# A graph network on one core: one comparison for five low one-hot tiles, column numbers in PSUM

## The diff under test

In the adjacency stage the five low tiles of a group are made by one `tensor_tensor` comparison, behind the group's five key tiles; the column numbers that it compares with are copied once as float32 into PSUM. The first four key tiles wait for their own buffer, the fifth for `s_low_free`, which TensorE's last visit of a group raises. TensorE waits for `s_low` ahead of each group. In the edge stage the column numbers move from SBUF to PSUM. Several stages now share the semaphores `s_step`, `s_asked` and `s_rooted`.

```diff
+        lanes = ctx.enter_context(nc.psum_tensor("adja_lanes", [P, P], F32))
...
+            v.tensor_copy(lanes[:, :], m.cols[:, 0:P]).then_inc(s_lanes, 1)
+            take(dve, s_lanes)
             with dve.Fori(0, NW // 2) as w2:
                 for i in range(2):
                     lo, hi = bounds(dve, w2 * 2 + i)
                     with dve.Fori(lo, hi, WU) as t:
                         for j in range(WU):
-                            take(dve, s_hot_free)
-                            v.tensor_scalar(hot_low[:, j, :], m.cols[:, 0:P], m.low[:, bass.ds(t + j, 1)], None,
-                                            ALU.is_equal)
+                            if j < WU - 1:
+                                take(dve, s_hot_free)
+                            else:
+                                take(dve, s_low_free)
                             v.tensor_scalar(hot_key[:, j, :], m.cols[:, :], m.key[:, bass.ds(t + j, 1)],
                                             m.first[:, bass.ds(w2 * 2 + i, 1)],
                                             ALU.subtract, ALU.is_equal).then_inc(s_hot, 1)
+                        v.tensor_tensor(hot_low[:, :, :], lanes[:, :].unsqueeze(1).to_broadcast([P, WU, P]),
+                                        m.low[:, bass.ds(t, WU)].unsqueeze(2).to_broadcast([P, WU, P]),
+                                        ALU.is_equal).then_inc(s_low, 1)
...
             def tile(i, j, first):
+                if j == 0:
+                    take(pe, s_low)
                 take(pe, s_hot)
...
-                last.then_inc(s_hot_free, 1)
-
-            pe.sem_inc(s_hot_free, WU)
+                last.then_inc(s_low_free if j == WU - 1 else s_hot_free, 1)
+
+            pe.sem_inc(s_hot_free, WU - 1)
+            pe.sem_inc(s_low_free, 1)
...
+        lanes = ctx.enter_context(nc.psum_tensor("edge_lanes", [P, P], F32))
...
+            run(v.tensor_copy(lanes[:, :], lane[:, :]))
...
-                        v.tensor_tensor(hot[:, q], lane[:, :].unsqueeze(1).to_broadcast([P, GT, P]),
+                        v.tensor_tensor(hot[:, q], lanes[:, :].unsqueeze(1).to_broadcast([P, GT, P]),
                                         rel[:, q, :].unsqueeze(2).to_broadcast([P, GT, P]), ALU.is_equal)
```

More of the change, by code:

```diff
@@ L186, in setup_phase @@
         s_x, s_idx, s_vec, s_w, s_y = sem("s_x"), sem("s_idx"), sem("s_vec"), sem("s_w"), sem("s_y")
-        s_const, s_step, s_rows, s_pool = sem("s_const"), sem("s_step"), sem("s_rows"), sem("s_pool")
+        s_step, s_asked, s_rooted = m.s_step, m.s_asked, m.s_rooted
+        s_const, s_rows, s_pool = sem("s_const"), sem("s_rows"), sem("s_pool")
         s_turned, s_q, s_qread = sem("s_turned"), sem("s_q"), sem("s_qread")
@@ L190, in setup_phase @@
         s_cnt, s_pref, s_rng, s_red = sem("s_cnt"), sem("s_pref"), sem("s_rng"), sem("s_red")
-        s_asked, s_rooted, s_nq, s_sh = sem("s_asked"), sem("s_rooted"), sem("s_nq"), sem("s_sh")
+        s_nq, s_sh = sem("s_nq"), sem("s_sh")
         s_blk, s_less, s_sign = sem("s_blk"), sem("s_less"), sem("s_sign")
@@ L497, in adjacency_phase @@
         ps = [ctx.enter_context(nc.psum_tensor(f"adja_ps{i}", [P, KEYS], F32)) for i in range(2)]
+        lanes = ctx.enter_context(nc.psum_tensor("adja_lanes", [P, P], F32))
         sort = Sort(ctx, nc, m, a, "adja", 0, SORT_A)
         s_hot, s_hot_free = sem("s_hot"), sem("s_hot_free")
+        s_low, s_low_free, s_lanes = sem("s_low"), sem("s_low_free"), sem("s_lanes")
         s_full = [sem(f"s_full{i}") for i in range(2)]
@@ L601, in attention_phase @@
         s_neg, s_e, s_eT, s_p, s_o, s_o_free = sem("s_neg"), sem("s_e"), sem("s_eT"), sem("s_p"), sem("s_o"), sem("s_o_free")
-        s_step, s_oT, s_oT_copied = sem("s_step"), sem("s_oT"), sem("s_oT_copied")
+        s_step, s_oT, s_oT_copied = m.s_step, sem("s_oT"), sem("s_oT_copied")
         NC = len(CHUNKS)
@@ L798, in norm_phase @@
     with ExitStack() as ctx:
-        s_step, s_asked, s_rooted, s_h, s_out = (ctx.enter_context(nc.semaphore(f"{tag}_{n}")) for n in
-                                                 ("s_step", "s_asked", "s_rooted", "s_h", "s_out"))
+        s_step, s_asked, s_rooted = m.s_step, m.s_asked, m.s_rooted
+        s_h, s_out = (ctx.enter_context(nc.semaphore(f"{tag}_{n}")) for n in ("s_h", "s_out"))
         m.sq = ctx.enter_context(nc.sbuf_tensor(f"{tag}_sq", [P, NB, D], F32))
@@ L860, in convolution_phase @@
             [sem(f"{n}{i}") for i in QS] for n in ("s_row", "s_ring", "s_in", "s_free", "s_spread", "s_full", "s_read"))
-        s_step, s_agg, s_agg_free, s_o, s_done = sem("s_step"), sem("s_agg"), sem("s_agg_free"), sem("s_o"), sem("s_done")
+        s_step, s_agg, s_o, s_done = m.s_step, sem("s_agg"), sem("s_o"), sem("s_done")
         s_none = sem("s_none")
@@ L1076, in propagation_phase @@
         ps_n = ctx.enter_context(nc.psum_tensor("prop_ps_n", [P, BANK], F32))
-        s_step, s_asked, s_rooted, s_fold = sem("s_step"), sem("s_asked"), sem("s_rooted"), sem("s_fold")
+        s_step, s_asked, s_rooted, s_fold = m.s_step, m.s_asked, m.s_rooted, sem("s_fold")
         s_chunk, s_fT = sem("s_chunk"), sem("s_fT")
@@ L1274, in edge_phase @@
         ps_s = ctx.enter_context(nc.psum_tensor("edge_ps_s", [P, HID], F32))
-        s_const, s_w, s_inv, s_step = sem("s_const"), sem("s_w"), sem("s_inv"), sem("s_step")
+        lanes = ctx.enter_context(nc.psum_tensor("edge_lanes", [P, P], F32))
+        s_const, s_w, s_inv, s_step = sem("s_const"), sem("s_w"), sem("s_inv"), m.s_step
         s_load, s_pay_free, s_attr, s_pay_dve, s_idx, s_half, s_t, s_attrT, s_h, s_pre, s_hid, s_seg = (
@@ L1551, in program @@
         m.s_sorted = [ctx.enter_context(nc.semaphore(f"sort_s_sorted{i}")) for i in range(2)]
+        m.s_step, m.s_asked, m.s_rooted = (ctx.enter_context(nc.semaphore(n)) for n in ("s_step", "s_asked", "s_rooted"))
         m.s_placed = ctx.enter_context(nc.semaphore("sort_s_placed"))
```

## The program it belongs to

```python
h = relu(layernorm(x)); x = x + attention(h, src, dst)        # softmax of cosines over each node's edges
h = relu(layernorm(x)); x = x + convolution(h, edge_attr_3)   # spherical harmonics, segment sum over dst
h = relu(layernorm(x))                                         # 10 steps of propagation:
f = 0.9 * dst_norm * segment_sum((f * src_norm)[src], dst) + 0.1 * h
x = x + f
h = relu(layernorm(x))                                         # edge stage:
m = relu(concat(h[dst], edge_attr_32) @ W1a + b1a) @ W1b + b1b
agg = segment_sum(m, src) / max(count, 1)
x = x + relu(concat(h, agg) @ W2a + b2a) @ W2b + b2b
```

## Where the time went without the edit

| what | us |
|---|---|
| median of 3 runs | 4300.65 |
| the profiled execution's own time | 4310.5 |
| its span | 4308.3 |
| busy in the span: PE / DVE / POOL | 2768.8 / 1950.7 / 2431.0 |
| adjacency stage, first low tile to the next stage's first work | 228.7 to 871.7 |
| adjacency, last GpSimd scatter starts | 863.5 |
| edge stage, first to last comparison | 2999.1 to 4217.9 |

### Profiler output for the unedited kernel

How to read it: one execution, slowest core, us unless ns; L and a number is a source line. 1 busy time by engine, 2 the same in 40 slices (tenths; PEclk the granted TensorE clock), 3 DMA queues, 4 the chain that set the end, 5 groups by cost and what they waited for, 6 DMA issues and landing times. The chain is left out here.

```text
span 4308.3 us, 67204 instructions
## 1 busy us (share of the span) xinstructions
PE 2768.8 (64%) x14351; PEld 1684.8 (39%) x14402; DVE 1950.7 (45%) x4635; ACT 821.9 (19%) x2238; POOL 2431.0 (56%) x2675
## 2 busy tenths in 40 slices
PE   0067777788883666666666669996555556555557
PEld 0022222245551333333333346664444444444444
DVE  7889899955553444444444431122222222222220
ACT  2011111156551111111111100000111111111111
POOL 0056776766304777777774046701776767776661
PEclk5589899977785555555555579996555555555555
DMA  7010111000001222222221101000222221122331
GB/s 277 0 31 23 23 23 23 23 22 23 12 0 39 57 57 55 56 56 55 55 57 46 29 21 23 23 1 15 36 37 37 36 36 38 37 36 35 35 35 11
DMA packets 318719, 165.35 MB, mean 38 GB/s; under 512 B 207566, under 2 KB 300030, under 8 KB 318462
## 3 DMA queue, kind: packets, MB, share of 16 engines
q0 software_dynamic: 78336, 55.49, 8.0%
q1 hardware_dynamic: 182750, 75.05, 6.9%
q10 hardware_dynamic: 57600, 34.43, 3.1%
HBM read 108.37 MB, written 55.16 MB: 38 GB/s over the span
## 5 line engine op out<-in xcount | busy, mean ns | idle before, releaser
L1319 POOL DMA_INDIRECT edge_half<-half_rows,edge_idx x880 | 855.2, 972 | 368.5 <-issue 259.0
L904 POOL DMA_INDIRECT conv_ring<-features,hw x784 | 742.2, 947 | 248.7 <-issue 242.9
L535 PE MATMUL adja_ps<-adja_hot_key,adja_hot_low 128*128 128x512 bf16 (+1 forms) x1950 | 457.7, 359 | 297.7 <-PEq L76 261.5
L1398 PE MATMUL edge_ps_s<-edge_hid,edge_hot 128*128 128x64 f32 x1760 | 415.4, 418 | 274.7 <-PEq L76 274.7
L1398 PEld LDWEIGHTS edge_ps_s<-edge_hid,edge_hot 128*128 128x128 f32 x1760 | 406.1, 330 | 370.1 <-issue 354.7
L481 POOL DMA_INDIRECT sorted_edges<-adja_pay,adja_place x416 | 417.2, 1003 | 185.6 <-issue 99.6
L525 DVE TENSOR_SCALAR adja_hot_key<-room 128x800 bf16<-128x800 int16 x1000 | 496.2, 496 | 0.0
L1354 DVE TENSOR_TENSOR edge_pre<-edge_ps_h,edge_half 128x256 f32<-128x256 f32 x220 | 93.3, 424 | 775.3 <-DMA edge_half<-half_rows,edge_idx 661.0
L535 PEld LDWEIGHTS adja_ps<-adja_hot_key,adja_hot_low 128*128 128x128 bf16 x2000 | 171.4, 104 | 584.1 <-issue 532.1
L1139 PE MATMUL prop_ps<-adjT,wide 128*96 128x512 bf16 (+1 forms) x1750 | 352.5, 358 | 38.5 <-PEq L76 38.5
L921 DVE TENSOR_TENSOR room<-conv_hot,room 128x1792 f32<-128x1792 f32 x100 | 202.5, 2025 | 209.3 <-DVEq L76 208.1
(11 more groups left out here) (287 smaller groups left out, 3709.8 us busy)
## 6 DMA issues: line engine op xcount, KB each, us to landing
sorted_edges<-setu_blank SPq DMA_DIRECT2D x32, 629.0 KB, 13.3
edge_pay<-sorted_edges SPq DMA_DIRECT2D x222, 68.0 KB, 2.0
edge_half<-half_rows,edge_idx POOLq DMA_INDIRECT x880
conv_ring<-features,hw POOLq DMA_INDIRECT x784
source_rows<-conv_ring SPq DMA_DIRECT2D x112, 112.0 KB
room<-source_rows ACTq DMA_DIRECT2D x100, 112.0 KB
wide<-source_rows ACTq DMA_DIRECT2D x100, 112.0 KB
adja_pay<-pay_in SPq DMA_DIRECT2D x104, 68.0 KB
```

What stands on the lines that cost most here:

```text
L535: last = nc.tensor.matmul(ps[i][:, c:c + n], hot_low[:, j, :], hot_key[:, j, c:c + n], start=first, stop=True, skip_group_check=True)
L904: pool.indirect_dma_start(ring[:, q, j, :], None, a.h, bass.IndirectOffsetOnAxis(src[:, g * UN + j:g * UN + j + 1], 0)).then_inc(s_row[q], 16)
L1319: pool.indirect_dma_start(half[:, q, j, :], None, a.half, bass.IndirectOffsetOnAxis(idx[:, q, j:j + 1], 0)).then_inc(s_half[q], 16)
L1398: last = nc.tensor.matmul(ps_s[:, :], hot[:, q, j, :], hid[:, q, j, :], start=first and j == 0, stop=True, skip_group_check=True)
```

## A guess before measuring

VectorE was taken to set the adjacency stage's pace, losing its overlap with TensorE: +77 us over 100 windows, some 25 us for the clock, less 22 us in the edge stage, sum +80 us: 4380 us, range 4300 to 4490.

## Measured

New time over old: 1.0521, so slower.

The changed kernel takes 4509.54 us (median of 4 runs, 4492.88 to 4517.21) where the kernel before takes 4296.47 us (4278.25 to 4310.8): a ratio of 1.0521, 95% interval 1.0465 to 1.0576, so 5.2% slower. The profiled execution took 4517.21 us with a span of 4515.4 us, 207.1 us more than the span of before.

The account below looks back on a forecast made before the run.

Parts of the forecast that it names:

- +80 us: Whole kernel: the sum of the adjacency stage's +77 us and some 25 us for the clock, less the edge stage's 22 us.
- VectorE gains nothing in work: Adjacency stage: five low tiles, 0.80 us of VectorE's queue per group, go; one comparison of about 0.83 us comes.
- loses the overlap: Adjacency stage: TensorE waits for the late low tile; the next group's first key tile needs a buffer its first visit frees.
- the term of 0.65 us: Adjacency stage, hand-over: estimated time from the end of the low tile to the next group's first key tile.
- A mixture adds some 25 us more: Adjacency stage: gaps on TensorE may lower its granted clock; a mix with slow groups adds some 25 us.
- a slow group near 4.9 us: Adjacency stage at lower clock: five visits of 0.67 us, the last key and the low tile.
- 3.48 us within a window: Adjacency stage, one group: 0.65 us hand-over, 5 x 0.40 us of keys and 0.83 us of low tile.
- 3.7 us at a window's end: Adjacency stage, group at a window end: TensorE's drain and bounds are the longer way, about 3.7 us.
- 7.2 us a window: Adjacency stage: a window takes 7.2 us instead of 6.43, +77 us over 100 windows.
- the stage's forecast of +102 us: Adjacency stage: +77 us over 100 windows and some 25 us more for a mixture with lower clock.
- 22 us at most: Edge stage: with column numbers in PSUM, contention with GpSimd's 880 gathers may go, giving back at most 22 us.
- GpSimd's scatters allow little gain: Adjacency stage: scatters fill it to within 7 us of its end, allowing little more than the other side's 4279 us.

## Review

### Why the prediction had the direction and not the size

The main cause of the 5.2%: with the low tiles of a group made behind its key tiles, in a single buffer, VectorE and TensorE hand each group over instead of overlapping. VectorE stands still 284.9 us in the adjacency stage, where it stood still 48.1 us before, and the stage grew from 643 to 889 us. With the low tiles made first and in two buffers, the same comparison from the same PSUM tile leaves 17.9 us of idle time and a stage of 675 us, the kernel at 4303.23 us against 4289.37 us before. Either of the two alone does not do it: with the low tiles first in one buffer the stage took 800 us, with two buffers and the low tiles last 899 us.

The stage can be split by the runs. VectorE's work, with hardly a wait, takes 577 us (the kernel with low tiles first in two buffers), 64 less than the 641 us in which the kernel before made its tiles. The hand-over at full clock adds about 215 us (792 us of stage with TensorE kept busy by unused products, less 577). The lower clock adds 97 (889 less 792). These are differences along one chain of runs, so that their sum, -64 + 215 + 97 = +248 us, has to meet the +246 measured and is no proof of the names. Other figures bear the names out: with TensorE kept busy VectorE waited 1.08 us (mean) for the first key tile of a group, 216 us over 200 groups; and where it had hardly a wait it was busy 560 us instead of 595 and idle 18 instead of 48.

The forecast was +80 us, the medians differ by 213. Point by point:

- "VectorE gains nothing in work" was nearly right where it was looked for: one comparison of 640 elements was put at 0.83 us and took 0.815, and the five small ones at 0.80 us. (The 0.83 us was called scaled, but 0.69 us x 640 / 512 is 0.86.) What it missed is that VectorE goes through the stage in 577 us where nothing holds it up. The comparison of 512 elements in the edge stage took 0.693 us with both inputs in SBUF and 0.692 us with one in PSUM. The Trainium skill, in "VectorE: DVE Perf Modes", section on the perf-mode tier table, has float32 two-tensor operations at their lowest rate whether an operand lies in PSUM or not; the trace agrees.
- That the change "loses the overlap", since TensorE cannot begin a group before its late low tiles and the next key tile needs a buffer that the first visit frees, was right. The step that failed is the term of 0.65 us from the end of the low tiles to the next key tile. It measured 1.07 to 1.08 us at the full clock: 0.27 until TensorE's first weight load, and 0.81 from there, for two weight loads and two products of 512 and 288 columns, to the next key tile. Over 200 groups 0.43 us is 86 us. The prediction gives no working for the 0.65 us; the one figure that it has for a visit at the full clock, four in about 1.4 us or 0.35 us each, is from a backlog and is a rate; behind a lone first visit the key tile started 0.81 us after its weight load, more than twice that.
- "A mixture adds some 25 us more" for the clock failed as well: it adds 97 us. With TensorE waiting about 2.4 us between bursts of five visits the granted clock of the stage fell from 0.93 to 0.77. Of 199 periods from group to group 59 began with a wait of 1.40 us, the visits 0.67 us apart, and took 5.23 us (means), the other 140 took 4.09 us, and with unused products in those waits, at a granted clock of 0.99, the mean was 3.95 us. The prediction put a slow group near 4.9 us (its parts, 5 x 0.67 + 0.48 + 0.83, make 4.7) and did not say how many there would be; 25 us pay for about 18 of 200 (an estimate, 25 / (4.9 - 3.5)). The Trainium skill's "TensorE: Matmul & The Clock Gate", in the section on HAM oscillation, tells of another kernel whose waits between bursts of products lower the clock anew each time. These runs agree in kind, but not in how often: here it was nearly every third burst.
- A group was put at 3.48 us within a window and 3.7 us at a window's end, 7.2 us a window. With the clock held up the two took 3.94 and 3.95 us, and a window 792 / 100 = 7.92 us; in the changed kernel it was 8.89 us. The missing 0.7 us at full clock is the hand-over's, which comes twice (2 x 0.43 us), and 0.1 us of key tiles, less the 0.2 us more that was put on a window's end without a working and that did not show. So the stage's forecast of +102 us lacked 72 us for the window at full clock and 72 us (97 less 25) for the clock.
- The edge stage was right: 22 us at most was predicted, 21.6 us came in the changed kernel, and with this part alone the stage was 20.2 us shorter and the kernel's ratio 0.9933 (0.9883 to 0.9984). Once one input of the comparison lies in PSUM no gather of the changed kernel takes over 0.998 us, where one took up to 1.304 us before, and all 103 of more than 1.01 us ran beside a comparison. The Trainium skill, in "SBUF — State Buffer", section on who interferes with whom, has VectorE contend with GpSimd's reads when both its inputs lie in SBUF; the trace agrees.
- That GpSimd's scatters allow little gain in this stage was right too: with the low tiles first and in two buffers, VectorE done 64 us sooner gave nothing, as the scatters then ended the stage, and ended it later (897 us instead of 864).

The sum of +80 us should have been +246 - 22 = +224 by these terms; the profiled span grew by 207 us, and the 17 us between lie in the stretch behind the stage, attention up to the convolution's first gather, which was shorter by 20 us. A profile with the old adjacency stage shows 21 us, so they are not the new adjacency stage's. In eight profiles this stretch, with the same 2926 products, took 407 to 458 us in the order of its granted clock, 0.90 to 0.78. Why the clock differs there from profile to profile stays open.

### What to carry to other kernels

When several operands of a producer are joined into one operation, put the joined operation ahead of the others and give it a second buffer: either alone left over 1.1 us idle per group here. A rate taken from a backlog is no measure of a hand-over; the wait to put in is that of a lone first item, from the consumer's first instruction to the producer's next. And price the clock of the engine that now waits, as well as the wait.

### What the runs showed of the hardware that was not expected

- Unused work can pay: ten 128x128 products in each of TensorE's waits made the changed kernel about 2.5% faster (4395.73 us against 4509.54 us, with the kernel before at 4289.37 and 4296.47 us beside them); the granted clock of the adjacency stage went from 0.77 to 0.99.
- GpSimd's scatters are lengthened by VectorE's work beside them, but not in step with its busy share: a scatter took 0.966 us (mean) with VectorE idle, 1.003 in the kernel before, 1.072 in the kernel with unused products, where VectorE was busy less than before, and 1.105 when VectorE had no gaps. What sets the size is not shown. VectorE's key tiles show little of it: in the changed kernel 496 ns beside scatters and 485 behind the last of them (means).
- Five like comparisons of 128 columns one behind another start 0.16 us apart, but where another engine waits for the last one they cost 0.93 us (mean), not 0.80, and more than one comparison of 640 columns, 0.815 us.
